# Expert tiles of a mixture-of-experts kernel: down products one tile later, and the DRAM round trip of the hidden rows split over two slots of the SP queue

## What was changed

The write of tile t and the reads of tile t used to stand in the same slot of the SP queue, with a wait for the write's landing between them. Now the slot writes tile k-3 and then reads back tile k-4. `h_rows` has three rows of tiles instead of two, and the down product, its split and its add come three tiles behind the gate products instead of two. `idw` keeps six tiles' numbers and weights instead of four. The tile loop (four tiles per turn) is unrolled, so that buffer numbers, semaphore counts and table addresses are constants. Waits on counts that the loop needed are restated in the new numbering; the adds to `out` still wait for the one before.

```diff
-    h_rows = nc.dram_tensor("h_rows", (2, P, F), f32, kind="Internal").ap()
+    h_rows = nc.dram_tensor("h_rows", (H_ROWS, P, F), f32, kind="Internal").ap()
...
         def run_tiles(eng, slot, last):
 
-            for k in range(4):
-                slot(k, k, k // 4)
-            loops = TILES // 4 - 2
-            with eng.Fori(0, loops) as j:
-                for u in range(4, 8):
-                    slot(4 * j + u, u, j + u // 4)
-            for k in range(4 * (loops + 1), TILES + last):
-                slot(k, k, k // 4)
...
+            for k in range(TILES + last):
+                slot(k)
+
+        def landed(k):
+
+            return 16 * (k // 2 + 1)
...
             @block.sync
             def _(eng):
...
-                    if u >= 3:
-                        b = (u - 3) % 2
-                        if u >= 5:
-                            wait_apart(eng, hl_done, k - 4)
-                        wait_apart(eng, blocks_done, k - 2)
-                        eng.dma_start(h_rows[b], h_blocks[:]).then_inc(h_out[b], 16)
-                        wait_apart(eng, h_out[b], 16 * moved_count(u, j, 3))
+                        row = eng.value_load(table[0:1, 1, k:k + 1], min_val=0, max_val=DUMMY)
+                        eng.dma_start(xg[:, k % 2], sorted_rows[bass.ds(row, P), :]).then_inc(load_row[k % 2], 16)
+                    t = k - 3
+                    if 0 <= t < TILES:
+                        eng.wait_ge(blocks_done, t + 1)
+                        if t >= H_ROWS:
+                            eng.wait_ge(moved[(t - H_ROWS) % 2], Q * landed(t - H_ROWS))
+                        eng.dma_start(h_rows[t % H_ROWS], h_blocks[:]).then_inc(h_out[t % 2], 16)
+                    t = k - 4
+                    if 0 <= t < TILES:
+                        eng.wait_ge(h_out[t % 2], landed(t))
+                        if t >= 2:
+                            eng.wait_ge(hl_done, t - 1)
                         for a in range(Q):
-                            eng.dma_start(h_moved[a * B:(a + 1) * B, b].rearrange("p i c s -> p i (c s)"),
-                                          h_rows[b, :, a * P:(a + 1) * P]
-                                          .rearrange("(i r) e -> r i e", r=B)).then_inc(moved[b], 16)
...
+                            eng.dma_start(h_moved[a * B:(a + 1) * B, t % 2].rearrange("p i c s -> p i (c s)"),
+                                          h_rows[t % H_ROWS, :, a * P:(a + 1) * P]
+                                          .rearrange("(i r) e -> r i e", r=B)).then_inc(moved[t % 2], 16)
+
+                run_tiles(eng, slot, 4)
...
             @block.gpsimd
...
+                def slot(k):
+                    if k >= 4:
+
+                        eng.wait_ge(added[(k - 4) % 2], landed(k - 4))
+                    if k + 1 < TILES:
+                        keep(k + 1)
+                    t = k - 3
+                    if t >= 0:
+                        eng.wait_ge(y_ready, t + 1)
+                        eng.indirect_dma_start(out, bass.IndirectOffsetOnAxis(idw[:, t % KEPT, 0:1].bitcast(u32), 0),
+                                               y[:, t % 2], None, compute_op=ALU.add).then_inc(added[t % 2], 16)
...
             @block.scalar
...
+                def slot(k):
+                    t = k - 3
+                    if k + 1 < TILES:
+                        high_x(k + 1)
+                    if t >= 0:
+                        eng.wait_ge(moved[t % 2], Q * landed(t))
+                        need(eng, down_done, t)
+                        A.activation(chunks_of(0), h_moved[:, t % 2], ACT.Copy).then_inc(hh_done, 1)
...
             @block.tensor
...
-                    if u >= 2:
-                        e = eng.value_load(table[0:1, 0, bass.ds(k - 2, 1)], min_val=0, max_val=E - 1)
-                        hi, lo = (t[1][:, bass.ds(e, 1), :].rearrange("p a n -> p (a n)") for t in (high, low))
-                        eng.wait_ge(hl_done, k - 1)
-                        need(eng, y_ready, k - 2)
+                    t = k - 3
+                    if t >= 0:
+                        e = eng.value_load(table[0:1, 0, t:t + 1], min_val=0, max_val=E - 1)
+                        hi, lo = (w[1][:, bass.ds(e, 1), :].rearrange("p a n -> p (a n)") for w in (high, low))
+                        eng.wait_ge(hl_done, t + 1)
+                        need(eng, y_ready, t)
```

More of the change, by code:

```diff
@@ L31 @@
 Q = P // B
+H_ROWS = 3
+KEPT = 6
 EARLY = 6
@@ L148, in moe_program @@
     xg = place("xg", [P, 2, ROW], f32)
-    idw = place("idw", [P, 4, 1 + E], i32)
+    idw = place("idw", [P, KEPT, 1 + E], i32)
     assert at[0] <= nc.sbuf_usable_end, (at[0], nc.sbuf_usable_end)
@@ L889, in run_tiles @@
         def run_tiles(eng, slot, last):
-            for k in range(4):
-                slot(k, k, k // 4)
-            loops = TILES // 4 - 2
-            with eng.Fori(0, loops) as j:
-                for u in range(4, 8):
-                    slot(4 * j + u, u, j + u // 4)
-            for k in range(4 * (loops + 1), TILES + last):
-                slot(k, k, k // 4)
-        def add_count(k, u, j, n):
-            q = u % 4 - n
-            return 2 * (j + (q // 4)) + q % 4 // 2 + 1
+            for k in range(TILES + last):
+                slot(k)
+        def landed(k):
+            return 16 * (k // 2 + 1)
         xbank, ybank = psum[4], psum[6]
-        def moved_count(u, j, n):
-            q = u % 4 - n
-            return 2 * (j + (q // 4)) + q % 4 // 2 + 1
         def chunks_of(part):
@@ L920, in _ @@
             def _(eng):
-                def slot(k, u, j):
-                    if u < TILES:
-                        if u >= 2:
+                def slot(k):
+                    if k < TILES:
+                        if k >= 2:
                             eng.wait_ge(tx_done, k - 1)
                             eng.wait_ge(ids_kept, k - 1)
-                        row = eng.value_load(table[0:1, 1, bass.ds(k, 1)], min_val=0, max_val=DUMMY)
-                        eng.dma_start(xg[:, u % 2], sorted_rows[bass.ds(row, P), :]).then_inc(load_row[u % 2], 16)
-                    if u >= 3:
-                        b = (u - 3) % 2
-                        if u >= 5:
-                            wait_apart(eng, hl_done, k - 4)
-                        wait_apart(eng, blocks_done, k - 2)
-                        eng.dma_start(h_rows[b], h_blocks[:]).then_inc(h_out[b], 16)
-                        wait_apart(eng, h_out[b], 16 * moved_count(u, j, 3))
+                        row = eng.value_load(table[0:1, 1, k:k + 1], min_val=0, max_val=DUMMY)
[11 more added lines that the diff above has]
+                            eng.wait_ge(hl_done, t - 1)
@@ L936, in slot @@
                         for a in range(Q):
-                            eng.dma_start(h_moved[a * B:(a + 1) * B, b].rearrange("p i c s -> p i (c s)"),
-                                          h_rows[b, :, a * P:(a + 1) * P]
-                                          .rearrange("(i r) e -> r i e", r=B)).then_inc(moved[b], 16)
-                run_tiles(eng, slot, 3)
+                            eng.dma_start(h_moved[a * B:(a + 1) * B, t % 2].rearrange("p i c s -> p i (c s)"),
+                                          h_rows[t % H_ROWS, :, a * P:(a + 1) * P]
+                                          .rearrange("(i r) e -> r i e", r=B)).then_inc(moved[t % 2], 16)
@@ L961, in _, with keep @@
-                keep(0, 0, 0)
-                run_tiles(eng, slot, 2)
+                def keep(k):
+                    eng.wait_ge(load_row[k % 2], landed(k))
+                    eng.tensor_copy(idw[:, k % KEPT], xg[:, k % 2, ID:ROW].bitcast(i32)).then_inc(ids_kept, 1)
+                def slot(k):
[8 more added lines that the diff above has]
+                                               y[:, t % 2], None, compute_op=ALU.add).then_inc(added[t % 2], 16)
@@ L963, in _ @@
+                keep(0)
+                run_tiles(eng, slot, 3)
                 eng.wait_ge(added[0], (TILES + 1) // 2 * 16)
@@ L968, in _, with high_x, slot @@
                 A = nc.scalar
-                def high_x(k, u):
+                def high_x(k):
                     eng.wait_ge(tx_done, k + 1)
-                    if u >= 2:
+                    if k >= 2:
                         eng.wait_ge(up_done, k - 1)
-                    A.activation(xg_t[:, u % 2, 0].rearrange("p c n -> p (c n)"), xbank[:, 0:D], ACT.Copy)\
+                    A.activation(xg_t[:, k % 2, 0].rearrange("p c n -> p (c n)"), xbank[:, 0:D], ACT.Copy)\
                         .then_inc(xh_done, 1)
[L978 to L986, removed]
+                def slot(k):
+                    t = k - 3
[5 more added lines that the diff above has]
+                        A.activation(chunks_of(0), h_moved[:, t % 2], ACT.Copy).then_inc(hh_done, 1)
+                    if k < TILES:
@@ L987, in slot @@
                         eng.wait_ge(gate_done, k + 1)
                         need(eng, blocks_done, k)
```

(69 more changed lines are left out.)

## What the kernel has to compute

```python
x = x + attn(layernorm(x))                      # delta = softplus(x W1 + b1), B and C products
x = x + ffn(layernorm(x))

def ffn(x):                                     # D = 256, F = 512, E = 8
    probs = softmax(x @ router)                 # top 2 of 8, weights normalised by a softmax
    h = silu(x @ gating[e]) * (x @ up[e])       # 512 wide
    out = sum over the two e of weight[e] * (h @ down[e])
```

## The kernel as it stood

| | |
|---|---|
| time, median of 2 runs | 1248.03 us (1247.54 to 1248.51) |
| profiled execution | 1254.62 us, span 1252.8 us |
| busy over the span | PE 74%, DVE 45%, ACT 35%, POOL 33% |
| from 400 to 600 us | PE 148.38 us of 200, granted clock 1.00, DMA share 0.50 |
| DVE block transpose (L1028) | x135, mean 711 ns |
| write `h_rows<-h_blocks` | x135, 256 KB, median 3.1 us to landing |
| load `xg<-sorted_rows` | x135, 132.5 KB, median 2.9 us to landing |
| add `out<-y,idw` | x135, median 4.2 us to landing |
| chain that ended last | DMA 33% of the span, SP queue 28% |

### Profiler output for the unedited kernel

How to read it: one execution, slowest core, us unless ns; L and a number is a source line. 1 busy time by engine, 2 the same in 40 slices (tenths; PEclk the granted TensorE clock), 3 DMA queues, 4 the chain that set the end, 5 groups by cost and what they waited for, 6 DMA issues and landing times.

```text
span 1252.8 us, 22539 instructions
## 1 busy us (share of the span) xinstructions
PE 924.4 (74%) x4602; PEld 734.7 (59%) x4603; DVE 563.8 (45%) x1633; ACT 433.9 (35%) x929; POOL 408.9 (33%) x446
## 2 busy tenths in 40 slices
PE   4888897886287777777777777777777777777785
PEld 3767675774165555556565555555555555565564
DVE  4678777785433333333333333333333333333332
ACT  3565655563223222222232222322332322222222
POOL 1156556556512222222222222222222222222222
PEclk8565556565589999999999999999999999999998
DMA  2345444422635545545554554554555545545554
GB/s 95 105 149 188 154 140 175 157 90 103 209 95 120 122 113 120 124 110 122 122 120 116 119 119 114 118 125 112 125 119 125 121 115 118 115 119 120 117 128 90
DMA packets 152663, 155.63 MB, mean 124 GB/s; under 512 B 18481, under 2 KB 123442, under 8 KB 152370
## 3 DMA queue, kind: packets, MB, share of 16 engines
q1 hardware_dynamic: 127042, 120.17, 30.6%
q0 software_dynamic: 25584, 35.08, 17.0%
HBM read 74.98 MB, written 80.19 MB: 124 GB/s over the span
## 4 chain that ended last, share of the span: by engine, by line
DMA 33%; SPq 28%; issue 9%; PE 2%; DVE 0%; ACT 0%; POOL 0%; POOLq 0%; ACTq 0%; DVEq 0%
DMA h_rows<-h_blocks 32%; SPq L937 17%; SPq L927 5%; SPq L928 4%; DMA h_moved<-h_rows 1%; SPq L265 0%; PE z L1057 0%; PE z L1058 0%; PE z L1059 0%; PE bank L1068 0%; SPq L894 0%; DMA out<-y,idw 0%; PE bank L1070 0%; PE bank L1069 0%; SPq L925 0%
## 5 line engine op out<-in xcount | busy, mean ns | idle before, releaser
L958 POOL DMA_INDIRECT out<-y,idw x135 | 210.4, 1558 | 291.5 <-ACT y L997 249.6
L1068 PE MATMUL bank<-down_hi,ht 128*128 x540 | 166.9, 309 | 184.9 <-DVE ht L1019 184.9
L1057 PE MATMUL z<-gate_up_hi,xg_t 128*128 x540 | 227.7, 422 | 41.5 <-issue 38.2
L1019 DVE TENSOR_TENSOR ht<-h_moved,ht 128x512 fp32r<-128x512 f32 x135 | 93.5, 692 | 359.5 <-ACT ht L985 359.5
L1068 PEld LDWEIGHTS bank<-down_hi,ht 128*128 128x128 f32 x540 | 103.3, 191 | 239.7 <-issue 239.6
L1059 PE MATMUL z<-gate_up_hi,xg_t 128*128 x540 | 213.1, 395 | 0.0
L1058 PE MATMUL z<-gate_up_lo,xg_t 128*128 x540 | 212.9, 394 | 0.0
L985 ACT ACTIVATE ht<-h_moved 128x512 fp32r<-128x512 f32 x135 | 85.0, 630 | 329.4 <-DMA h_moved<-h_rows 329.4
L997 ACT ACTIVATE y<-bank,idw 128x256 f32<-128x256 f32 x135 | 64.1, 475 | 308.5 <-PE bank L1070 283.7
L1028 DVE STREAM_TRANSPOSE h_blocks<-h 128x512 f32<-128x512 f32 x135 | 96.0, 711 | 159.1 <-DMA h_rows<-h_blocks 158.4
L368 POOL DMA_INDIRECT sorted_rows<-rows,pos x128 | 129.1, 1008 | 95.7 <-DVE pos L707 63.5
(11 more groups left out here) (135 smaller groups left out, 1239.9 us busy)
## 6 DMA issues: line engine op xcount, KB each, us to landing
h_rows<-h_blocks SPq DMA_DIRECT2D x135, 256.0 KB, 3.1
h_moved<-h_rows SPq DMA_DIRECT2D x540, 64.0 KB
xg<-sorted_rows SPq DMA_DIRECT2D x135, 132.5 KB, 2.9
x<-x_in SPq DMA_DIRECT2D x16, 512.0 KB, 4.0
out<-x SPq DMA_DIRECT2D x16, 512.0 KB, 2.7
gate_up_raw<-gate_up_in SPq DMA_DIRECT2D x12, 512.0 KB, 5.0
down_raw<-down_in SPq DMA_DIRECT2D x12, 256.0 KB, 5.6
out<-y,idw POOLq DMA_INDIRECT x135, 4.2
```

The lines of the kernel that those rows point to most:

```text
L958: eng.indirect_dma_start(out, bass.IndirectOffsetOnAxis(idw[:, (u - 2) % 4, 0:1].bitcast(u32), 0), y[:, u % 2], None, compute_op=ALU.add). ...
L1019: V.tensor_tensor(chunks_of(1), h_moved[:, u % 2], chunks_of(0).bitcast(f32), ALU.subtract).then_inc(hl_done, 1)
L1057: T.matmul(bank, xg_t[:, u % 2, 0, c], hi[:, w], start=c == 0, stop=False)
L1068: T.matmul(ybank[:, 0:D], ht[:, 0, c], hi[:, w], start=c == 0, stop=False)
```

## Measured

The edit saved 14.7% of the run time.

The changed kernel took 1064.01 us (median of 2 runs, 1062.98 to 1065.04), against 1248.03 us before: a ratio of 0.8526, 95% interval 0.8487 to 0.8564, or 184 us less.

The account below looks back on a forecast made before the run. SP's write landing plus own work bounds the kernel at 6.57 us a tile, GpSimd's adds next at 5.6: 135 x (6.57 - 5.6) = 131 us saved, about 1 us added at the fill, about 1118 us; predicted 1115, range 1065 to 1165.

Parts of the forecast that it names:

- SP's wait for its own write: SP queue: write landing in series with SP's own work sets 6.57 us a tile; the change removes the landing.
- The turn that was read: SP queue before the change: 2.88 us for the write to land, then 3.69 us until the next write.
- GpSimd's adds, each issued only when the last has landed: GpSimd after the change: serialized scatter-adds are the next limit, at 5.6 us a tile.
- The time from an add's start to its landing and the small copy: GpSimd, where y was already there: 4.66 us from an add's start to the landing and copy.
- The time from there to the next add: GpSimd, where y was already there: 0.91 us from the copy to the next add's start.
- is off the path now: Register work that unrolling drops: said to be off the path, with no saving counted for it.
- TensorE's floor: TensorE: busy 4.95 us a tile; a kernel moving toward that would take near 1040 us.
- The feared way to end slower: All engines: fetching straight-line code stretches landings and issue to 6.9 us a tile, 1293 us; slower by over 2%: chance 0.02.

## Review

### Why the gain was larger than predicted

The main cause of the measured outcome: before, the SP queue issued the write of a tile's blocks, waited 3.2 us on average for it to land and only then issued the reads, in series with 3.4 us of its own work, 6.63 us a tile in all. The new order takes the landing out of that series. The next limit is GpSimd, which adds the finished rows of each tile (y, written by ScalarE) to the output and issues an add only when the last has landed; with the loop kept that cycle takes 6.04 us, and unrolling lets it turn in 5.24 us. (6.63 - 5.24) x 135 tiles = 188 us, against 184 us measured. The two parts need each other: the order alone, with the loop kept, took 1168.7 us (81 us saved against 1249.7 us for the kernel before, measured beside it), unrolling alone with the old order took 1202.0 us (48 us saved), and both 1064.0 us (184 us saved), 55 us more than the sum.

- That SP's wait for its own write bounds the kernel, and that the change takes it off the path: right. In the changed kernel the SP queue has 0% of the chain of waits (28% before), and SP waits for GpSimd instead. The turn that was read, 2.88 us of landing and 3.69 us of SP's own work, was not a typical one (3.22 and 3.44 us on average over 400 to 900 us), but its sum was nearly so: 6.57 us against 6.63 us.
- That GpSimd's adds, each issued only when the last has landed, would be the next limit, not TensorE or SP: right. With the adds of odd tiles sent to a second tensor, so that two could be under way (the output lacks those tiles), the kernel took 980.9 us. With the loop put back on GpSimd's stream alone it took 1205.6 us.
- The time from an add's start to its landing and the small copy of the next tile's numbers and weights (to `idw`) that follows on GpSimd, put at 4.66 us: right in size, in part by luck. It measured 4.63 us on average (1.56 us of instruction plus 236.2 / 77 us of waiting, to the copy's start). The row was read in the old order with the loop, where SP's transfers stood elsewhere; with the new order and the loop kept it was 5.17 us, and only unrolling brought it back.
- The time from there to the next add, put at 0.91 us (copy and start): wrong, and this is the step that failed. It measured 0.19 + 0.42 = 0.61 us on average, of which 0.30 us is still waiting for y; where y was there, 0.34 us. The forecast read the 0.91 us from looped code and carried it into unrolled code, having said that the register work dropped by unrolling "is off the path now". It was off the path in the kernel before, where GpSimd had 2.06 us a tile between its copy and its add. The change made GpSimd the limit, so the same work would have been on it. The forecast saved 6.57 - 5.6 = 0.97 us a tile, the kernel 6.63 - 5.24 = 1.39 us. Of the 0.42 us between them (57 us in 135 tiles), 0.30 us or 41 us is this step; the rest is 0.03 us of landing, 0.03 us of rounding 5.57 up to 5.6, and 0.06 us of the period before.
- Unrolling was worth far more than the register work itself, which the forecast did not see. With the loop put back on GpSimd alone, the kernel took 1205.6 us: the way from copy to add grew by 0.27 us and the landing by 0.86 us (4.63 to 5.49), together 153 us in 135 tiles, against 142 us measured. One reason is shown: SP's next row load, write and reads go out when GpSimd's copy frees the row buffer, so whatever lies between that copy and the add moves the add into this train. Three idle copies, 0.38 us in all, added to GpSimd in unrolled code, cost 25 us ahead of the copy and 114 us behind it (1088.6 and 1178.3 us); the landing was 4.64 and 5.26 us. Within the changed kernel, too, adds that began 0.5 us or more ahead of the row load landed after 4.54 us, and those that began between 0.5 us ahead of it and 0.25 us behind it after 5.05 us. The last 0.23 us, from 5.26 us with the three copies to the loop's 5.49 us, are not explained: both kernels began their adds 0.12 to 0.13 us ahead of the row load on average.
- Why an add that meets this train lands later is argued, not shown. An add that takes 4.6 us of a 5.2 us period always has SP's train beside it, and the mean DMA share between 600 and 800 us of the changed kernel is 0.63. The Trainium skill, DMA: Bandwidth & Descriptors, section Queues, rings and completion order, says that each DMA engine takes turns between its queue rows, a whole packet at a time; by that rule an add that meets SP's packets waits behind them, and one that starts ahead waits less. The 4.54 and 5.05 us of the changed kernel agree with it; no run here looked at a single DMA engine.
- TensorE's floor, put at 4.95 us a tile (150.84 us busy in 200, over 30.5 tiles) and 1040 us in all: wrong. With two adds under way TensorE was busy for 199.66 of 200 us at 4.47 us a tile, and the kernel took 981 us. Part of the 4.95 us is the end of a matmul's recorded duration wherever TensorE then stopped: one of the gate products is recorded at 0.39 us while the next starts 0.23 us after it, and in the kernel before TensorE stopped inside every tile. How much of the 0.48 us that makes was not worked out. (By the forecast's own terms 4.95 us would have given 1248 - 135 x (6.57 - 4.95) + 1 = 1030 us, not 1040.) Neither moved the forecast of 1115 us.
- The feared way to end slower, by fetching straight-line code for 135 tiles, did not come about, but fetching is there: with the old order unrolled, the page has 103 packets and 1.22 MB of instructions, against 37 and 0.38 MB before. The gain of unrolling was larger than whatever they cost, as that kernel ran 48 us faster than the looped one. That cost was not measured apart.

Left open: whether the 0.5 us that GpSimd's stream lost by unrolling, where y was there, lay in the computed semaphore counts or in the extra semaphore increment that followed each computed wait. Both came and went together in these kernels. Open too is why, with the loop kept on GpSimd, unrolling all other engines cost 37 us (1205.6 against 1168.7 us).

### What to carry to other kernels

When a change removes the bound of a pipeline, price the next engine's cycle in the code that the change leaves, not in the rows of before: instructions that hid in slack become the limit, and each 0.1 us a tile is here 13.5 us. Ask of each wait that ends last what it releases: here one small copy on GpSimd lets SP go on with a row load, a write and four reads, and moving 0.38 us of work from one side of that copy to the other was worth 90 us. A floor read from summed busy time of pipelined matmuls in a stretch with stalls is too high; the distance between starts in an unbroken run is the measure.

### What the runs showed of the hardware

- Where the SP queue issues a 132.5 KB row load, a 256 KB write and four 64 KB reads one right after another, the same indirect add of 128 rows took 4.54 us from start to landing when it began 0.5 us or more ahead of the row load (68 adds of the changed kernel), 5.05 us when it began between 0.5 us ahead and 0.25 us behind (18 adds), and 4.20 us when it began more than 0.5 us behind (5 adds).
- Three independent GpSimd copies of 128 x 9 started 0.13 us apart and took 0.38 us in all before the next, though one is recorded at 0.19 us.
- With a loop, computed counts and a semaphore increment behind a computed wait, GpSimd's add started 0.64 us or more after the copy's end with its data long there (0.68 us on average with loops on every engine); with constants mostly 0.15 us.
- Code shows in the DMA queues: 104 packets and 1.22 MB of instructions in the unrolled changed kernel, 37 packets and 0.38 MB in the looped one.
